# A language-model block on one core: another order of the head and of the first MLP unit, and the residuals turned through the values' bank

### Which function is being tuned?

```python
# x [4, 512] tokens; 8 shards of 1575 rows; E = 1024
h = sum over shards of W[shard][clip(x - start, 0, vs - 1)] + 8 * bias + pos_emb
h = h + attn(layernorm(h), w_qkv, w_dense)      # 32 query heads, 8 key/value heads, head size 128, causal
h = h + ffn(layernorm(h), up, down, perm)       # 16 blocks of 64 -> 256 -> 64

def attn(q, w_qkv, w_dense):
    qs, ks, vs = split(q @ w_qkv.T)
    scores = einsum('bskgd,btkd->bkgst', qh, kh) / sqrt(128)
    probs = softmax(where(causal, scores, lowest))
    return einsum('bkgst,btkd->bskgd', probs, vh).reshape(4, 512, 4096) @ w_dense.T

def ffn(x, up, down, perm):
    t = x[:, perm] in 16 blocks of 64
    t = gelu(t @ up[h]) @ down[h]               # block by block
    return t[:, argsort(perm)]
```

### What was edited?

The head takes another order: the positions of two tiles are added before the first statistics, root and shift of a tile follow each other directly, and the turns come after them. In batches 1 to 3 the residual turns H go to the values' bank `pv` and no longer to the `fb` banks; they have semaphores of their own, and a turn waits until the one before it has been copied, while values wait for all turns ahead of them. The order of the first MLP unit is changed as shown.

```diff
@@ -56,7 +56,7 @@
        "PV2 Tb3 V PV3 VT")
 STATS = ("S0 N0 Q2 D0 Ta0 D1 Tb0 S1 N1 Q3 D2 Ta1 D3 Tb1 S2 D4 D5 N2 D6 D7 Z0 PV0 Z1 Ta2 Z2 Q0 Tb2 Z3 S3 Z4 PV1 K N3 "
          "Q1 Ta3 Z5 PV2 Z6 Tb3 V Z7 PV3 VT")
-MLP0 = ("S0 N0 Q2 Y0 Ta0 H0 Y1 Tb0 f H1 S1 H2 E1 N1 Q3 H3 Ta1 D0 Tb1 H4 S2 H5 E2 p F D1 H6 D2 N2 H7 D3 D4 D5 D6 D7 u0 "
+MLP0 = ("S0 N0 Q2 H0 Y0 Y1 H1 Ta0 H2 Tb0 f S1 H3 E1 N1 Q3 H4 Ta1 D0 H5 Tb1 D1 H6 S2 E2 p F D2 H7 D3 N2 D4 D5 D6 D7 u0 "
         "u1 PV0 u2 u3 Ta2 Q0 Tb2 S3 P N3 PV1 o K U0 U1 Ta3 PV2 U2 U3 Q1 Tb3 V PV3 VT")
 MLP = ("S0 N0 Q2 q D0 Ta0 f D1 Tb0 S1 N1 Q3 D2 Ta1 D3 Tb1 S2 p F D4 D5 N2 D6 D7 u0 u1 PV0 u2 u3 Ta2 Q0 Tb2 S3 P N3 "
        "PV1 o K U0 U1 Ta3 PV2 U2 U3 Q1 Tb3 V PV3 VT")
@@ -68,7 +68,7 @@
         "PV1 Q0 N3 K Q1 Ta3 PV2 Tb3 V PV3 VT")
 LAST = ("S0 N0 Q2 D0 Ta0 D1 Tb0 S1 N1 Q3 W D2 Ta1 PV0 Tb1 S2 D3 D4 N2 D5 Ta2 PV1 Tb2 S3 D6 N3 D7 PV2 Ta3 d0 Tb3 d1 "
         "PV3")
-START = ("A G0 G1 G2 G3 J0 B0 B1 J1 La0 B2 B3 Lb0 J2 La1 X0 X1 Lb1 B4 B5 J3 La2 X2 X3 Lb2 B6 B7 La3 X4 X5 Lb3 X6 X7 "
+START = ("A G0 G1 G2 G3 J0 J1 B0 B1 J2 La0 Lb0 B2 B3 J3 La1 Lb1 X0 X1 B4 B5 La2 Lb2 X2 X3 B6 B7 La3 Lb3 X4 X5 X6 X7 "
          "Q0 K Q1 V VT")
 REST = "D0 D1 D2 D3 D4 Z0 Z1 D5 Z2 Z3 D6 D7 Z4 Z5 Z6 Z7 Y0 Y1"
 
@@ -138,14 +138,27 @@
 
 
 STEPS = schedule()
+
 JOBS = ("Q", "K", "V", "D", "H", "Z", "Y", "B", "X", "O", "end O")
 
 
+def aside(s):
+
+    return s.b > 0 and s.kind == "H"
+
+
 class Tally:
 
 
     def __init__(self):
-        jobs = [s for s in STEPS if s.kind in JOBS and s[:2] != ("B", 0)]
+        jobs = [s for s in STEPS if s.kind in JOBS and s[:2] != ("B", 0) and not aside(s)]
+        self.side = {s: n for n, s in enumerate(s for s in STEPS if aside(s))}
+
+        self.sides, self.values, sides, values = {}, {}, 0, 0
+        for s in STEPS:
+            self.sides[s], self.values[s] = sides, values
+            sides += aside(s)
+            values += s.kind == "PV"
         self.at = {s: n for n, s in enumerate(STEPS)}
         self.job = {s: n for n, s in enumerate(jobs)}
         self.qk = {s: n for n, s in enumerate(s for s in jobs if s.kind in ("Q", "K"))}
@@ -324,6 +337,8 @@
         rstd_done = sem("rstd_done")
         row_ready = sem("row_ready")
         job_full = sem("job_full")
+        side_full = sem("side_full")
+        side_free = sem("side_free")
         bank_free = [sem("bank0_free"), sem("bank1_free")]
         split_hi = sem("split_hi")
         w_in = [sem(f"w_in{k}") for k in range(RAW)]
@@ -383,8 +398,17 @@
 
             return prob[:, 0:E] if b == 0 and c % 2 else row_buf[:, :]
 
+        def product_at(s):
+            return pv[:, :] if aside(s) else fb[:, bank(s), :]
+
+        def filled(s):
+
+            return (side_full, tally.side[s] + 1) if aside(s) else (job_full, full(s))
+
         def free(s):
 
+            if aside(s):
+                return side_free, tally.side[s] + 1
             return bank_free[bank(s)], job[s] // 2 + 1
 
         block = ctx.enter_context(nc.Block())
@@ -473,7 +497,9 @@
 
                 pe.wait_ge(tpa_free, turn_a(Step("Tb", s.b, s.g, s.i)) + 1)
                 if head(s) > 0:
-                        pe.wait_ge(pv_free, head(s))
+                    pe.wait_ge(pv_free, head(s))
+                if tally.sides[s] > 0:
+                    pe.wait_ge(side_free, tally.sides[s])
                 for j in range(TT - 1):
                     at = slice(PT_OFF[j], PT_OFF[j] + S - j * P)
                     product(pv[:, j * P:S], v_hi[:, j, :], v_lo[:, j, :], pt_hi[:, r, at], pt_lo[:, r, at],
@@ -500,11 +526,18 @@
                                  h == 0, h == HQ - 1)
                 return mm
 
-            def four(dst, blocks):
-
+            def four(s, blocks):
+
+                if aside(s):
+                    pe.wait_ge(pv_free, tally.values[s])
+                    if tally.side[s] > 0:
+                        pe.wait_ge(side_free, tally.side[s])
+                    dst = pv[:, :]
+                else:
+                    dst = start_job(s)
                 for j in range(4):
                     mm = pe.transpose(dst[:, j * P:(j + 1) * P], blocks(j), ident[:, :])
-                mm.then_inc(job_full, 1)
+                mm.then_inc(filled(s)[0], 1)
 
             def up(dst, w, weight, rows, done):
 
@@ -577,12 +610,12 @@
                         pe.wait_ge(*free(Step("B", s.b, 0, 7)))
                     elif s.i == 0:
                         pe.wait_ge(first_free, 8)
-                    four(start_job(s), lambda j: h_tok[:, c, (4 * half + j) * P:(4 * half + j + 1) * P])
+                    four(s, lambda j: h_tok[:, c, (4 * half + j) * P:(4 * half + j + 1) * P])
                 elif s.kind == "Z":
                     half, c = s.i // 4, s.i % 4
                     if c == 0:
                         pe.wait_ge(*free(Step("D", s.b, G - 1, 4 * half + 3)))
-                    four(start_job(s), lambda j: hacc[:, 4 * half + j, c * P:(c + 1) * P])
+                    four(s, lambda j: hacc[:, 4 * half + j, c * P:(c + 1) * P])
                 elif s.kind == "Y":
                     pe.wait_ge(root_diag if s.i else mean_diag, s.b + 1)
                     dst = start_job(s)
@@ -607,7 +640,7 @@
                     c, half = s.i // 2, s.i % 2
                     if half == 0:
                         pe.wait_ge(row_ready, 4 * s.b + (c + 1))
-                    four(start_job(s), lambda j: normal(s.b, c)[:, (4 * half + j) * P:(4 * half + j + 1) * P])
+                    four(s, lambda j: normal(s.b, c)[:, (4 * half + j) * P:(4 * half + j + 1) * P])
                 elif s.kind == "U":
                     n, w = PAIRS * s.b + s.i // 4, s.i % 4
                     if w == 0:
@@ -655,9 +688,9 @@
 
             def normalise_tokens(b, c):
                 if b > 0 and c > 0:
-                    act.wait_ge(job_full, full(Step("X", b, 0, 2 * c - 1)))
+                    act.wait_ge(*filled(Step("X", b, 0, 2 * c - 1)))
                 elif c > 1:
-                    act.wait_ge(job_full, full(Step("X", b, 0, 2 * c - 3)))
+                    act.wait_ge(*filled(Step("X", b, 0, 2 * c - 3)))
                 act.activation(normal(b, c), h_tok[:, c, :], ACT.Identity,
                                scale=rstd[:, c:c + 1], bias=shift[:, c:c + 1]).then_inc(row_ready, 1)
 
@@ -705,10 +738,10 @@
                     half, c = s.i // 4, s.i % 4
                     if s.i == 0 and s.b > 0:
                         act.wait_ge(stored, 128 * s.b)
-                    act.wait_ge(job_full, full(s))
+                    act.wait_ge(*filled(s))
                     act.activation(hacc[:, 4 * half:4 * half + 4, c * P:(c + 1) * P],
-                                   fb[:, bank(s), :].rearrange("p (j t) -> p j t", j=4), copy)\
-                       .then_inc(bank_free[bank(s)], 1)
+                                   product_at(s).rearrange("p (j t) -> p j t", j=4), copy)\
+                       .then_inc(free(s)[0], 1)
                 elif s.kind == "Y":
                     act.wait_ge(job_full, full(s))
                     act.activation((rstd2 if s.i else mean2)[:, :], fb[:, bank(s), :], copy)\
@@ -737,9 +770,9 @@
                     normalise_tokens(s.b, s.i % TT)
                 elif s.kind == "X":
                     c, half = s.i // 2, s.i % 2
-                    act.wait_ge(job_full, full(s))
+                    act.wait_ge(*filled(s))
                     act.activation(xn_hi[:, 4 * half:4 * half + 4, c * P:(c + 1) * P],
-                                   fb[:, bank(s), :].rearrange("p (j t) -> p j t", j=4), copy).then_inc(x_hi, 1)
+                                   product_at(s).rearrange("p (j t) -> p j t", j=4), copy).then_inc(x_hi, 1)
                     if s.b > 0 and half == 1 and c + 1 < TT:
                         normalise_tokens(s.b, c + 1)
                 elif s.kind == "U":
@@ -914,8 +947,8 @@
                     c, half = s.i // 2, s.i % 2
                     at = (slice(None), slice(4 * half, 4 * half + 4), slice(c * P, (c + 1) * P))
                     dve.wait_ge(x_hi, 8 * s.b + (s.i + 1))
-                    dve.tensor_tensor(xn_lo[at], fb[:, bank(s), :].rearrange("p (j t) -> p j t", j=4),
-                                      xn_hi[at], ALU.subtract).then_inc(bank_free[bank(s)], 1)
+                    dve.tensor_tensor(xn_lo[at], product_at(s).rearrange("p (j t) -> p j t", j=4),
+                                      xn_hi[at], ALU.subtract).then_inc(free(s)[0], 1)
                 elif s.kind == "P":
                     n = PAIRS * s.b + s.i
                     if s.i == 0:
```

### What does the profiler show before the change?

One profiled execution on the slowest core, in us unless ns is written; L12 is line 12 of the kernel. 1 busy time (PEld: TensorE's weight loads), 2 busy tenths in 40 slices (PEclk: granted clock), 3 DMA queues, 4 the chain that ended last, 5 costly groups with the idle time before them and its releaser, 6 DMA issues.

```text
span 2676.7 us, 35616 instructions
## 1 busy us (share of the span) xinstructions
PE 2602.3 (97%) x12864; PEld 2103.9 (79%) x12864; DVE 1244.3 (46%) x3114; ACT 1233.2 (46%) x3054; POOL 906.8 (34%) x726
## 2 busy tenths in 40 slices
PE   5999999999999999999999999999999999999997
PEld 3788888887877777888887777788888777778883
DVE  4444444454544444455454444445545354444443
ACT  3544444445454554445445445544544444444432
POOL 3333333332333333332333333343332333333312
PEclk9999999999999999999999999999999999999998
DMA  4222223322322222432222322252222223222222
GB/s 145 64 68 75 71 72 112 88 73 60 103 79 79 83 72 87 130 81 65 74 88 75 91 82 81 72 137 72 70 82 78 76 87 91 83 72 67 71 72 83
DMA packets 112129, 221.49 MB, mean 83 GB/s; under 512 B 13394, under 2 KB 13394, under 8 KB 111956
## 3 DMA queue, kind: packets, MB, share of 16 engines
q1 hardware_dynamic: 104400, 193.78, 24.4%
q0 software_dynamic: 7424, 25.17, 3.4%
q10 hardware_dynamic: 132, 0.27, 0.0%
HBM read 202.40 MB, written 16.78 MB: 82 GB/s over the span
## 4 chain that ended last, share of the span: by engine, by line
PE 91%; DVE 4%; ACT 3%; issue 1%; DMA 0%; ACTq 0%; POOL 0%; DVEq 0%
PE fb L448 22%; PE fb L450 21%; PE fb L449 21%; PE tp L469 4%; PE sc L448 2%; PE sc L449 2%; PE sc L512 2%; PE sc L450 2%; PE fb L521 2%; PE pv L448 2%; PE pv L450 2%; PE pv L449 2%; ACT w_hi L654 1%; PE sc L460 1%; PE fb L506 1%; PE pv L481 1%
## 5 line engine op out<-in xcount | busy, mean ns | idle before, releaser
L960 POOL TENSOR_TENSOR w_lo<-w_raw,w_hi 128x512 fp32r<-128x512 f32 x640 | 820.6, 1299 | 1605.3 <-ACT w_hi L654 1605.3
L448 PE MATMUL fb<-xn_hi,w_hi 128*128 128x512 f32 x1536 | 609.9, 397 | 3.5 <-DVE stats L859 1.7
L450 PE MATMUL fb<-xn_hi,w_lo 128*128 128x512 f32 x1536 | 600.9, 391 | 0.0
L449 PE MATMUL fb<-xn_lo,w_hi 128*128 128x512 f32 x1536 | 599.6, 390 | 0.0
L654 ACT ACTIVATE w_hi<-w_raw 128x512 fp32r<-128x512 f32 x640 | 382.9, 632 | 383.3 <-PE fb L450 383.3
L448 PE MATMUL fb<-at_hi,w_hi 128*128 128x512 f32 x992 | 394.4, 398 | 8.3 <-DVE hacc L854 6.2
L670 ACT ACTIVATE prob<-sc,neg_max 128x128 f32<-128x128 f32 (+3 forms) x512 | 263.5, 527 | 279.7 <-DVE neg_max L807 273.8
L450 PE MATMUL fb<-at_hi,w_lo 128*128 128x512 f32 x992 | 387.6, 391 | 0.0
L449 PE MATMUL fb<-at_lo,w_hi 128*128 128x512 f32 x992 | 386.9, 390 | 0.0
L448 PEld LDWEIGHTS fb<-xn_hi,w_hi 128*128 128x128 f32 x1536 | 289.1, 188 | 82.1 <-issue 18.8
L450 PEld LDWEIGHTS fb<-xn_hi,w_lo 128*128 128x128 f32 x1536 | 288.8, 188 | 62.1
(11 more groups left out here) (160 smaller groups left out, 3440.2 us busy)
## 6 DMA issues: line engine op xcount, KB each, us to landing
w_raw<-in_w_qkv SPq DMA_DIRECT2D x384, 256.0 KB, 2.7
w_raw<-in_w_dense SPq DMA_DIRECT2D x256, 256.0 KB, 2.7
h_rows<-hacc SPq DMA_DIRECT2D x32, 256.0 KB, 2.3
h_tok<-in_pos SPq DMA_DIRECT2D x12, 512.0 KB, 6.2
mlp_w<-in_w_mlp SPq DMA_DIRECT2D x24, 256.0 KB, 3.0
first_pos<-in_pos SPq DMA_DIRECT2D x4, 512.0 KB, 7.2
end_w<-in_w_mlp SPq DMA_DIRECT2D x8, 256.0 KB, 4.4
hacc<-in_x_row SPq DMA_DIRECT2D x3, 192.0 KB, 8.4
```

Source lines behind the costliest of these rows:

```text
L448: pe.matmul(dst, a_hi, b_hi, start=first, stop=False)
L449: pe.matmul(dst, a_hi, b_lo, start=False, stop=False)
L450: return pe.matmul(dst, a_lo, b_hi, start=False, stop=last)
L960: pool.tensor_tensor(w_lo[:, m % RW, :], w_raw[:, m % RAW, :], w_hi[:, m % RW, :], ALU.subtract)\
```

### What were the times without the change?

| what | value |
|---|---|
| median of 3 runs | 2677.96 us (2677.09 to 2679.35) |
| profiled execution, its own time | 2678.52 us |
| its span | 2676.7 us |
| TensorE matmul busy | 2602.3 us (97%) |
| VectorE, ScalarE, GpSimd busy | 1244.3, 1233.2, 906.8 us |
| TensorE waiting for `edges` (L600), once | 15.8 us |
| TensorE tp L469 waiting for `pt_lo`, 22 times | 9.4 us |
| TensorE fb L506 waiting for `row_buf`, 5 times | 5.5 us |
| TensorE tp L469 waiting for `prob` L815, 4 times | 4.4 us |

### What did the forecast say?

The prediction took TensorE to bound the kernel: 2678.0 us, less 4 for the head, plus 2 for the first MLP units, is 2676.0; less 0.5 for slow first query matmuls, 2675.5 us. Range 2670.5 to 2680 us.

### Faster or slower?

About level: a run takes 0.25% less time than it did.

The changed kernel takes 2670.48 us in the median (2669.44 to 2671.53) against 2677.13 us for the kernel before beside it: 6.65 us less. The ratio is 0.9975 with a 95% interval of 0.9966 to 0.9984. The prediction had 2675.5 us and no change.

A forecast was written before the change was run, and what follows sets the result against it.

The forecast's parts named there:

- The head's term: Head: the new order gains 4 us, so the first query product starts near 47.6 us instead of 51.58 us.
- the first step: Head, tile 0: with tile 1's positions added right after tile 0's, the shift of tile 0 comes about 4.4 us earlier.
- The failing step: Head, later tiles: the same loop runs, but ScalarE's copies and weight splits stay in it, so 4 us of gain is kept.
- The slow first query matmuls: First query matmuls after the head: 0.5 us less for the chance that fewer are slow (first 0.80 us, mean 397 ns).
- the sign: First MLP unit of batches 1 to 3: a loss of 0.6 us per unit, 2 us in all.
- two losses: First MLP unit: 1.3 us idle moves to Y1, awaiting Q2's bank; only a 0.45 us residual turn remains between the probabilities' turns.
- partly offset: Later in the first MLP unit: free feed banks make up part of the 2 us loss; no size of their own given.
- The strongest way to the other side: Residual turns in one bank wait for each ScalarE copy, 3 us per unit; head gains only 2 us: 2685 us; slower 0.09.

### Why was the prediction wrong?

**The main cause.** The change is 6.65 us faster (2670.48 against 2677.13 us, ratio 0.9975, 0.9966 to 0.9984), and most of that is the new order of the head: with it alone the kernel took 2671.05 us against 2677.39, and the way from the first edge product to the first query matmul fell from 35.80 to 30.31 us (30.27 with the whole change). In the old order VectorE came to the shift of tile 0 only after the statistics of tile 1, so the chain held TensorE's wait of 1.81 us for the positions of tile 1 and that tile's products, at 1.9 to 2.1 us each. In the new order the shift stands ahead of those statistics and comes at 24.06 instead of 29.13 us. Counted from the start of the first positions add (15.86 us, 16.30 us before), it comes 4.6 us sooner, although the two products ahead of it took as long as before (2.08 and 1.92 us, 2.08 and 1.91 before); the whole way to the first query matmul, counted so, is 5.6 us shorter (29.72 us, 35.28 before).

**TensorE's clock: a second way to much the same gain.** In the old order the fp32 products ran until 35.6 us at the durations of the lower of TensorE's two levels (1.2 GHz). In the new order TensorE works through the first four B products without the wait of 1.81 us, and from the third on they take 1.02 to 1.16 us, which is the upper level (2.4 GHz; the granted clock, as a share of full speed, is 1.00 from 22.0 to 38.4 us). That these products made the old order dear is shown: with nothing changed but extra, unread matmuls that kept TensorE at work, the head's way from the first edge product to the first query matmul fell from 35.80 to 31.02 us, or by 4.2 us counted from the first positions add. It does not follow that the changed kernel's gain is the clock's. In another execution of the new head, with the unit's old order behind it, the products of tile 2 took 1.89 and 1.67 us instead of 1.02 (granted clock 0.50 from 28 to 31 us), and the way from the first positions add to the first query matmul was 29.72 us all the same: in the new order the products of tile 2 are off the chain. The new order with the products of tile 1 at the lower level too was not run. An estimate from the rows of the changed kernel puts that at some 0.4 us: at the 2.13 us from one slow product to the next (19.44 to 21.57 us) the fourth would end at 25.6 us, and VectorE takes its statistics at 25.20 us. So order and clock overlap, and their shares are not to be added. The Trainium skill, TensorE: Matmul & The Clock Gate, section What's actually happening, says of the clock gate that "the default state is throttled, and activity releases the throttle"; the trace agrees, with 2.08 us for the first B product after pauses of 2.5 and 2.1 us, and 1.02 us for the same product after unread matmuls.

**The head's term: right in mechanism, too small.** The prediction took 4 us for the head, since ScalarE's copies and weight splits stay in the loop of the later tiles, and set the first query matmul at 47.6 us. It started at 45.58 us, and the head after its first edge product gained 5.5 us. The reading of the first step was good (the shift of tile 0 about 4.4 us earlier; it was 5.1 us, of which 0.5 us is an earlier start of the whole head). The failing step is that it let the gain shrink on the later tiles, where it grew: their shifts came 6.5, 8.2 and 7.2 us earlier. Moving the positions of tile 1 alone gave 5.28 us; placing root and shift together alone gave 2.40 us, as TensorE then still waited for the positions of the later tiles (1.95, 0.87 and 1.66 us).

**The slow first query matmuls.** The prediction allowed 0.5 us for them. The stretch from the first query matmul to the first scores went from 25.75 to 24.92 us: 0.83 us in this execution. It is not a fixed amount, as the same head gave 25.78 us there (46.24 to 72.02 us) in the run with the new head, the turns in the values' bank and the unit's old order.

**The first MLP unit: the sign was wrong, and this is the larger part of the miss.** The prediction counted a loss of 2 us in the three units, and they gained 1.8 us: 3.8 us of difference, where the head makes 1.5. (Another 0.9 us is the kernel before itself, 2677.13 us beside the change and 2678.0 us in the prediction's sum.) It saw two losses: that Y1 would wait for the bank of Q2, and that too little work would be left between the two turns of the probabilities. Both are there: Y1 waits 1.41 us, the second turn 0.50 us, and the new order costs 0.9 us a unit, where 0.6 was predicted (88.80 us against 87.87 us with the old order in the same banks). What it passed over with "partly offset" was larger, 1.5 us a unit (89.41 to 87.87 us with the residual turns in the values' bank alone). The old order had one residual turn between the dense products D1 and D2 and one between D2 and D3. Two feed banks taken in turn then give neighbouring dense products the same bank, and each waits until VectorE has added the one before. The timeline of the kernel before shows it in batch 3:

```profile
2079.04 0.60 PE L506 MATMUL fb<-ident,h_tok 128*128 128x128 f32 x4
2079.39 0.48 PE L448 MATMUL fb<-at_hi,w_hi 128*128 128x512 f32 x1
...
2082.23 0.60 PE L506 MATMUL fb<-ident,h_tok 128*128 128x128 f32 x4
2083.26 0.47 PE L448 MATMUL fb<-at_hi,w_hi 128*128 128x512 f32 x1 [0.43 <-DVE hacc L854]
```

After the turn at 2079.04 us the next product starts 0.35 us later; after that at 2082.23 us, and after the next one at 2086.07 us, it starts 1.03 us later, with a wait for `hacc`: 0.68 us twice in each such unit, 1.4 of the 1.5 us. With the turns in another bank dense products take the two feed banks in turn again, and with the old order kept they follow such turns after 0.35 and 0.36 us. The Trainium skill, Perfetto Trace Analysis, section Matmuls, says that independent groups of matmuls should go through different banks so that emptying one overlaps the next; the 87.87 us agree.

**The strongest way to the other side.** It had the residual turns waiting for ScalarE's copy in their one bank, 3 us a unit. The waits of TensorE in the trace after have no such line: there is always other work between two turns.

**What stays open.** The last stretch, from the last head's scores to the end, took 94.65 us before and 95.83 us after, and 92.15 to 96.04 us in the other profiles. The code there is the same in all of them. The windows of 14 us in which the mean and the root are spread (window, length, then busy us and instructions of TensorE, its weight loads, VectorE, ScalarE and GpSimd, the granted clock, DMA share and GB/s), before and after:

```profile
2620.10:2634.10 14.00, 8.51 (x34) 4.78 (x34) 8.75 (x24) 2.88 (x5) 6.40 (x6) 0.87 0.42 127
```

```profile
2611.40:2625.40 14.00, 8.92 (x32) 4.78 (x31) 7.42 (x22) 2.89 (x5) 6.37 (x7) 0.79 0.42 131
```

The granted clock is 0.87 and 0.79; with the positions of tile 1 alone moved, where the stretch took 92.15 us, it is 1.00 in that window. In these three, the lower it is, the longer the stretch. What decides it in one execution was not tried. It also hides the units in the whole times: with the new head alone the kernel took 2671.05 us, only 0.6 us more than with the whole change, and the last stretch of its profile took 93.82 us. It is why a difference of one or two us between two whole times is not read here as that of a unit, and why the traces, where the units repeat within 0.1 us, carry the verdict on them.

### What carries over to other kernels?

In a serial head or tail, look at the duration of the same matmul at several places, and ask whether it stands on the chain there. In this head products of 1.9 to 2.1 us were dear in the old order, where the next step of VectorE waited for them, and cost nothing for tile 2 in the new one, where root and shift went first. So two things help, and they overlap: keeping TensorE at work, and letting the other engines do first what does not need its products. Where jobs take two banks in turn, write down which bank each gets: one small job between two long ones puts these on the same bank, and they no longer overlap with their readers. Moving that job to another bank and reordering around it are two changes, and should be priced apart.

### What did the runs show of the hardware?

The granted clock of the records and the durations of matmuls can differ early in a run. In the first window here, of the kernel before (columns as above), it stands at 1.00 for the first 20 us, while the fp32 half of B that starts at 17.59 us took 2.08 us, the duration of the lower level. Later in the head the two agree: the second window is of the run with the new head and the unit's old order, where the granted clock is 0.50 and the products of tile 2 took 1.89 and 1.67 us.

```profile
0.00:20.00 20.00, 3.00 (x5) 1.21 (x6) 8.96 (x14) 1.49 (x2) 4.77 (x10) 1.00 0.74 266
```

```profile
28.00:31.00 3.00, 3.00 (x5) 0.95 (x4) 0.61 (x3) 2.65 (x6) 2.22 (x2) 0.50 0.23 67
```

The Trainium skill, TensorE: Matmul & The Clock Gate, section Seeing it yourself, warns that the recorded events of the clock gate have been seen to be unreliable; the 2.08 us at a recorded 1.00 agree, and the durations were used here. The level is also not the same in two executions of the same head: the B product of tile 2 took 1.02 us at 27.15 us in the changed kernel and 1.89 us at 27.80 us with the same head and the unit's old order.
